# Fewer embedding tables looked up by one-hot matmul, more of them gathered: a recommender tower on one core

### What does this kernel compute?

```python
e = jnp.stack([tbl_0[ids[:, 0]], ..., tbl_38[ids[:, 38]]], axis=1)   # 512 x 39 x 32
p = e[:, ROW, :]                                                     # the 741 pairs i < j
q = e[:, COL, :]
z = jnp.einsum('bpc,apc,bpa->bp', p, w, q)                           # 512 x 741
h = jnp.concatenate([z, dense_ctx], axis=1)                          # 512 x 757
h = jnp.maximum(h @ W_top1 + b_top1, 0.0)                            # 512 x 512
h = jnp.maximum(h @ W_top2 + b_top2, 0.0)                            # 512 x 256
return h @ W_top3                                                    # 512 x 1
```

### What does the change do?

Block 4 is gathered and no longer looked up: three sets of four tables stay, seven blocks are gathered, in the order 2, 4, 5, 6, 7, 8, 9. The ids of sets 0 and 1 are spread ahead of all look-ups, those of set 2 between look-ups of set 1. `TURN_LEAD` goes from 2 to 1, and some steps ahead of a turn or at a block's end leave out their fill; later steps make two. Two of the layer-1 parts of the fifth chunk are no longer staged through `spare_ps` (4 fills fewer) but begun in the ring's PSUM, where the last chunk is added (`begin`). The matrix that spreads the ids comes as 12x12 and is broadcast.

```diff
-KINDS = ["look", "look", "gather", "look", "look", "gather", "gather", "gather", "gather", "gather"]
+KINDS = ["look", "look", "gather", "look", "gather", "gather", "gather", "gather", "gather", "gather"]
-SET_ROWS = [1000, 1000, 1250, 1250]
+SET_ROWS = [1000, 1000, 1250]
...
-FILLS = [("fill", m, c, half) for c in range(Z_CHUNKS - 1) for m in range(M1) for half in range(HALVES)]
-
-TURN_LEAD = 2
+
+BEGUN = 2
+PARTS = [(m, c) for c in range(Z_CHUNKS - 1) for m in range(M1) if c < Z_CHUNKS - 2 or m >= BEGUN]
+FILLS = [("fill", m, c, half) for m, c in PARTS for half in range(HALVES)]
+
+TURN_LEAD = 1
...
     spread(0, 1, 2)
-    look(0, 2)
+    steps.append(("warm", 4))
     spread(3)
-    for h in range(4, 2 * len(LOOK_BLOCKS)):
-        look(0, 1)
-        spread(h)
-    look(0, SET_CHUNKS[0] - looked[0])
+    look(0, 8)
     steps.append(("dense",))
     group(0, 0)
-    look(1, 8)
+    for h in range(4, 2 * len(LOOK_BLOCKS)):
+        look(1, 1)
+        spread(h)
+    look(1, SET_CHUNKS[1] - looked[1])
     group(1, 0)
...
-    for k in range(4):
-        if k:
-            look(3, 2)
-        group(3, k)
-        look(3, 1)
     for n in range(LOOK_BLOCKS[-1], BLOCKS):
...
-            ahead = sum(len(g) == 2 for g in GROUPS[LAST_BLOCK]) - 1 - k if n == LAST_BLOCK else LANES
-            fill(last, 2 if len(FILLS) - filled[0] > ahead + 1 and n == LAST_BLOCK else 1)
+            if k == len(pairs) - 2 - TURN_LEAD and turned[0] < n + 1 < BLOCKS and filled[0] % HALVES == 0:
+                continue
+
+            left = len(pairs) - 1 - k
+            room = 2 * left if n == LAST_BLOCK else left + 2 * len(pairs) - TURN_LEAD - 4
+            if len(GROUPS[n]) > len(pairs) and k == len(pairs) - 1 and steps[-2][0] == "sum":
+                continue
+            fill(last, 2 if n >= LAST_BLOCK - 1 and len(FILLS) - filled[0] > room + 1 else 1)
+    steps.extend(FILLS[filled[0]:])
+    steps.append(("begin", 0))
     while summed[0] < ROUNDS:
         steps.append(("sum", summed[0]))
         summed[0] += 1
-    steps.extend(FILLS[filled[0]:])
+    for m in range(1, BEGUN):
+        steps.append(("begin", m))
...
+            def begin(m):
+                c = Z_CHUNKS - 2
+                pe.wait_ge(z_kept, c + 1)
+                pe.wait_ge(multiplied, hidden1_units[m] + 1)
+                nc.tensor.matmul(hidden1_ps[m], w1_sb[:, c, LANES * m:LANES * (m + 1)], z_sb[:, c, :],
+                                 start=True, stop=False)
...
             for m in range(M1):
                 nc.tensor.matmul(hidden1_ps[m], w1_sb[:, c, LANES * m:LANES * (m + 1)], z_sb[:, c, :],
-                                 start=True, stop=True).then_inc(hidden1_made, 1)
+                                 start=m >= BEGUN, stop=True).then_inc(hidden1_made, 1)
```

More of the change, by code:

```diff
@@ L216 @@
 ENTRY = {entry: p for p, entry in enumerate(ENTRIES)}
-assert sum(step[0] == "fill" for step in STEPS) == HALVES * M1 * (Z_CHUNKS - 1)
+assert [step for step in STEPS if step[0] == "fill"] == FILLS
 def ends_part(step):
@@ L282, in build @@
         narrow_ids_sb = z_flat[0:LOOKED_UP, 2 * BATCH:2 * BATCH + BATCH // 2].bitcast(f16)
-        spreading_sb = z_flat[0:LOOKED_UP, 3 * BATCH:3 * BATCH + LOOKED_UP * LANES // 2].bitcast(f16).rearrange(
-            "p (i m) -> p i m", m=LANES)
+        spreading_sb = z_flat[0:LOOKED_UP, 3 * BATCH:3 * BATCH + LOOKED_UP // 2].bitcast(f16)
         warming_sb = rows_flat[:, (len(GATHER_BLOCKS) - 1) * BATCH:len(GATHER_BLOCKS) * BATCH].bitcast(bf16)
@@ L289, in build @@
         spare_ps = psum("spare_ps", [LANES, BATCH])
-        hidden1_ps = [u_ps[:, m // 2, m % 2, :] for m in range(M1)]
-        hidden2_ps = [u_ps[:, RING - 1, m, :] for m in range(M2)]
+        hidden1_units = [UNITS - RING + m // 2 for m in range(M1)]
+        hidden1_ps = [u_ps[:, ENTRY["unit", k] % RING, m % 2, :] for m, k in enumerate(hidden1_units)]
+        hidden2_ps = [u_ps[:, ENTRY["unit", UNITS - 1] % RING, n, :] for n in range(M2)]
         y_ps = spare_ps[:, 0:LANES]
@@ L360, in build @@
         TAIL_LOADS = 4 * 16
-        PARTS = M1 * (Z_CHUNKS - 1)
+        ADDED_PARTS = len(PARTS) - M1
         block = stack.enter_context(nc.Block())
@@ L378, in _ @@
             pool.wait_ge(partials_kept, M1)
-            for k in range(PARTS - M1):
-                m = k % M1
+            for k, (m, c) in enumerate(PARTS[M1:]):
                 pool.wait_ge(parts_staged, k + 1)
-                if k >= M1:
-                    pool.wait_ge(parts_added, k - M1 + 1)
+                if c > 1:
+                    pool.wait_ge(parts_added, PARTS.index((m, c - 1)) - M1 + 1)
                 pool.tensor_tensor(partial_sb[:, m, :], stage(k), partial_sb[:, m, :], ALU.add).then_inc(parts_added, 1)
@@ L392, in _ @@
             sp.dma_start(short_ids_sb, short_ids).then_inc(short_ids_loaded, 16)
+            sp.dma_start(spreading_sb, spreading).then_inc(spreading_loaded, 16)
             sp.dma_start(ids_sb[:], ids).then_inc(ids_loaded, 16)
-            sp.dma_start(spreading_sb, spreading).then_inc(spreading_loaded, 16)
             load_w(0)
@@ L422, in keep_part @@
             def keep_part(m, c):
-                act.wait_ge(partials_made, M1 * c + m + 1)
+                act.wait_ge(partials_made, PARTS.index((m, c)) + 1)
                 if c == 0:
@@ L428, in keep_part @@
                     return
-                k = M1 * (c - 1) + m
+                k = PARTS.index((m, c)) - M1
                 if k >= STAGE_SLOTS:
@@ L535, in _ @@
                         multiply(k)
-            dve.wait_ge(parts_added, PARTS - M1)
+            dve.wait_ge(parts_added, ADDED_PARTS)
             for m in range(M1):
@@ L555, in wait_for_slot @@
                     return
-                kind, k = ENTRIES[p - RING][:2]
+                kind, k, *half = ENTRIES[p - RING]
                 if kind == "unit":
@@ L559, in wait_for_slot @@
                 elif kind == "ids":
-                    pe.wait_ge(ids_halved, p - RING + 1)
+                    pe.wait_ge(ids_halved, 2 * k + half[0] + 1)
                 else:
@@ L576, in wait_for_spare @@
                 else:
-                    pe.wait_ge(parts_staged, M1 * (before[2] - 1) + before[1] + 1)
+                    pe.wait_ge(parts_staged, PARTS.index(before[1:]) - M1 + 1)
             def warm_up(count):
@@ L592, in spread_ids @@
                     item = QUAD * s + 2 * h + half
-                    last = nc.tensor.matmul(u_ps[:, p % RING, half, :], spreading_sb[:, item, :], narrow_ids_sb,
+                    last = nc.tensor.matmul(u_ps[:, p % RING, half, :], spreading_sb[:, item:item + 1].broadcast_to([LOOKED_UP, LANES]), narrow_ids_sb,
                                             start=True, stop=True)
@@ L680, in _ @@
             pe.wait_ge(warming_cleared, 1)
-            warm_up(8)
-            for step in STEPS:
-                if step == ("look", 0, 0):
-                    warm_up(4).then_inc(warmed, 1)
-                if step[0] == "ids":
+            warm_up(7)
+            def begin(m):
[4 more added lines that the diff above has]
+                                 start=True, stop=False)
+            for step in STEPS:
+                if step[0] == "warm":
+                    warm_up(step[1]).then_inc(warmed, 1)
+                elif step[0] == "begin":
+                    begin(step[1])
+                elif step[0] == "ids":
                     spread_ids(step[1], step[2])
@@ L712, in _ @@
                         last.then_inc(hidden2_made, 1)
-            pe.wait_ge(parts_staged, PARTS - M1)
+            pe.wait_ge(parts_staged, ADDED_PARTS)
             for n in range(M2):
@@ L791 @@
         "placing": placing,
-        "spreading": np.repeat(np.eye(LOOKED_UP, dtype=np.float16)[:, :, None], LANES, axis=2),
+        "spreading": np.eye(LOOKED_UP, dtype=np.float16),
     }
```

### What does the profiler show before the change?

How to read it: one execution, slowest core, us unless ns; L and a number is a source line. 1 busy time by engine, 2 the same in 40 slices (tenths; PEclk the granted TensorE clock), 3 DMA queues, 4 the chain that set the end, 5 groups by cost and what they waited for, 6 DMA issues and landing times.

```text
span 188.1 us, 3814 instructions
## 1 busy us (share of the span) xinstructions
PE 176.4 (94%) x1620; PEld 56.6 (30%) x1620; DVE 150.3 (80%) x146; ACT 36.8 (20%) x55; POOL 112.9 (60%) x112
## 2 busy tenths in 40 slices
PE   6899995996899899999999999999999999999994
PEld 2222332341243222332223232233223223234440
DVE  3587799999999689798999889999998866775500
ACT  2518302000100120120212021112115121122503
POOL 0678777878878777777777777789320232535200
PEclk9999999999999999999999999999999999999999
DMA  6999940100000010110000100110000000000000
GB/s 192 368 354 402 394 133 10 14 14 13 13 16 14 11 17 13 15 14 14 14 14 14 17 14 11 17 14 0 2 3 0 3 0 0 3 0 0 5 0 0
DMA packets 6793, 10.13 MB, mean 54 GB/s; under 512 B 2676, under 2 KB 5192, under 8 KB 6648
## 3 DMA queue, kind: packets, MB, share of 16 engines
q1 hardware_dynamic: 3112, 6.00, 8.9%
q0 software_dynamic: 2944, 1.51, 5.1%
q10 hardware_dynamic: 720, 2.37, 3.6%
HBM read 9.88 MB, written 0.00 MB: 53 GB/s over the span
## 4 chain that ended last, share of the span: by engine, by line
PE 81%; DVE 12%; DMA 2%; issue 2%; ACT 1%; SPq 0%; DVEq 0%
PE u_ps L642 28%; PE z_ps L658 23%; PE spare_ps L675 9%; PE spare_ps L605 8%; DVE product_sb L511 6%; DVE one_hot_sb L499 5%; PE u_ps L709 4%; PE u_ps L593 3%; DMA z_sb<-in_spreading 2%; PE u_ps L703 2%; PE spare_ps L621 2%; DVE rest_sb L484 1%; PE z_ps L549 1%; PE spare_ps L581 1%; ACT e_sb L443 1%
## 5 line engine op out<-in xcount | busy, mean ns | idle before, releaser
L511 DVE TENSOR_TENSOR product_sb<-u_ps,e_sb 128x1024 f32<-128x1024 f32 x95 | 111.7, 1218 | 16.7 <-PE u_ps L642 16.4
L374 POOL DMA_INDIRECT rows_sb<-in_tbl,ids_sb x92 | 92.4, 1004 | 32.7 <-issue 27.7
L642 PE MATMUL u_ps<-e_sb,w_sb 32*128 32x512 f32 (+2 forms) x368 | 59.9, 638 | 3.7 <-ACT e_sb L443 2.4
L658 PE MATMUL z_ps<-product_sb,summing_sb 128*32 128x512 f32 x380 | 50.3, 603 | 0.0
L499 DVE TENSOR_SCALAR one_hot_sb<-half_ids_sb,row_marks_sb 128x2048 bf16<-128x2048 f16 x36 | 25.6, 756 | 4.1 <-ACT half_ids_sb L418 2.1
L642 PEld LDWEIGHTS u_ps<-e_sb,w_sb 32*128 32x128 f32 (+2 forms) x368 | 17.1, 183 | 27.7 <-DVE product_sb L511 17.9
L675 PE MATMUL spare_ps<-z_sb,w_sb 128*32 128x256 f32 x320 | 23.7, 379 | 0.0
L384 POOL TENSOR_TENSOR partial_sb<-rest_sb,partial_sb 128x512 f32<-128x512 f32 x6 | 7.7, 1276 | 20.8 <-ACT rest_sb L432 20.8
L658 PEld LDWEIGHTS z_ps<-product_sb,summing_sb 128*32 128x32 f32 x380 | 8.0, 108 | 35.3 <-DVE product_sb L511 22.0
L384 POOL TENSOR_TENSOR partial_sb<-table_sb,partial_sb 128x512 f32<-128x512 f32 x10 | 12.6, 1276 | 9.2 <-ACT table_sb L432 9.1
L605 PE MATMUL spare_ps<-one_hot_sb,table_sb 128*32 128x512 bf16 x144 | 14.8, 397 | 2.8 <-DVE one_hot_sb L499 2.7
(11 more groups left out here) (36 smaller groups left out, 72.0 us busy)
## 6 DMA issues: line engine op xcount, KB each, us to landing
w_sb<-in_w SPq DMA_DIRECT2D x1, 1536.0 KB, 11.6
rows_sb<-in_tbl,ids_sb POOLq DMA_INDIRECT x92, 2.4
table_sb<-in_set ACTq DMA_DIRECT2D x2, 640.0 KB, 7.3
table_sb<-in_set ACTq DMA_DIRECT2D x2, 512.0 KB, 4.3
w_sb<-in_w_slabs SPq DMA_DIRECT2D x1, 640.0 KB, 16.5
w_sb<-in_w_slabs SPq DMA_DIRECT2D x1, 576.0 KB, 15.2
w_sb<-in_w_slabs SPq DMA_DIRECT2D x1, 512.0 KB, 14.3
w_sb<-in_w SPq DMA_DIRECT2D x1, 512.0 KB
```

What stands on the lines that cost most here:

```text
L374: pool.indirect_dma_start(rows_sb[:, g, t, q, :], None, tables[k], bass.IndirectOffsetOnAxis(ap=ids_sb[:, t, k:k + 1], axis=0),).then_inc( ...
L511: dve.tensor_tensor(product_sb[:, k % PRODUCT_SLOTS], u_ps[:, ENTRY["unit", k] % RING], factor, ALU.mult).then_inc(multiplied, 1)
L642: last = nc.tensor.matmul(u_ps[:, ENTRY["unit", k] % RING, half, :], w_sb[row:row + rows, slab, :], moving, start=True, stop=True, tile_po ...
L658: last = nc.tensor.matmul(z_ps[DIM * group:DIM * (group + 1), :], summing_sb[:, DIM - row:2 * DIM - row], product_sb[:, (t // 2) % PRODUCT ...
```

### What were the times without the change?

| | before |
|---|---|
| device time, median of 3 runs | 191.59 us (191.12 to 197.66) |
| the profiled execution's own time | 189.86 us |
| its span in the trace | 188.1 us |
| TensorE busy (PE) | 176.4 us, 94% |
| VectorE busy (DVE) | 150.3 us, 80% |
| GpSimd busy (POOL) | 112.9 us, 60% |
| ScalarE busy (ACT) | 36.8 us, 20% |

### What did the forecast say?

Bound before: VectorE until about 49 us, then TensorE; after, GpSimd's gathers up to block 8's turn. That turn 8.4 to 9.9 us later, plus 1 to 2 us behind it, gave 201 us, range 196 to 205.

### Did it help?

Slower: a run takes 10.3% more time than it did.

| | before | after |
|---|---|---|
| device time, median | 191.36 us (190.61 to 197.66, 4 runs) | 208.49 us (208.34 to 208.68, 4 runs) |
| ratio to before, 95% interval | | 1.103 (1.096 to 1.109) |
| span of the profiled execution | 188.1 us | 206.6 us |
| block 8's turn on TensorE begins at | 122.1 us | 131.6 us |
| from there to the end of the span | 66.0 us | 75.0 us |

The kernel is 9 to 10% slower, and its 208.49 us lie beyond the range of 196 to 205. The last two lines of the table divide the 18.5 us of the two spans: 9.5 us are lost up to the turn of block 8, 9.0 us behind it.

What follows compares the result with a forecast made beforehand.

Steps and rivals of the forecast that it cites:

- Saved work: Look-ups, one-hots and table split of the fourth set, off TensorE and VectorE: alone, block 4 comes 13 to 17 us earlier.
- The gathers as the new bound: GpSimd, one gather every 1.25 us: 16 more ahead of blocks 5 to 9 put block 8's turn at 130.5 to 132 us.
- The rival it named: Gathers start earlier, block 8 lands near 126 us, later fills hide in waits: about 193 us; within 2% had 0.09.
- The work behind that turn: From block 8's turn to the span's end: 66 us as before, plus 1 to 2 us for fills and begun parts.

### Why the prediction named one cause and missed the other

**What made the kernel slower.** Two things of about equal size. The gathers of one more block, issued 1.25 us apart by GpSimd, bring every later block 20 us later, where block 8's rows had lain ready only some 10 us ahead of its turn (complete near 112 us, turned at 122.1); its turn now comes at 131.6. And the new order of the layer-1 half parts behind the turn of block 8 takes 75.0 us where 66.0 sufficed. With the fourth set gathered and the old order kept, the kernel took 198.3 us, against 191.4 before the change and 208.5 after it.

**Saved work: true, but over-sized.** The prediction said that the look-ups taken out would, alone, bring block 4 forward by 13 to 17 us. Without the 16 extra gathers (block 4's rows by plain loads, whatever the ids) block 4's first contraction began at 54.5 us instead of 64.1, 9.6 us earlier. The savings of TensorE and VectorE (6.5 and 9.6 us by its rows) were added as if each counted in full: with the look-ups gone from between the units, TensorE waits 0.40 us a step for VectorE's multiplications there. That kernel took 188.3 us, 1.3% less than before the change.

**The gathers as the new bound: right.** It said that block 8 would be turned at 130.5 to 132 us instead of 122.1, after waits at the turns of blocks 5 to 8. The turn came at 131.6 us, after waits of 8.2, 3.3, 0.9 and 0.8 us. In three kernels with the same gathers (the half parts paired evenly, TensorE kept busy, the old order), it came at 130.1 to 131.5 us. The rival it named, in which block 8's rows land near 126 us, did not come about. The reading that carried this was the cadence of GpSimd (0.94 us busy, 0.30 us gap) times a count, not its busy share of 60%, which looks like slack. By the Trainium skill ("DMA: Bandwidth & Descriptors", section "Issuing engine by pattern") indirect transfers are GpSimd's. The trace agrees: all 108 stand on its queue, those of the block moved from TensorE with them.

**The work behind that turn: the step that failed.** It said that from the turn on the work "is what it was, 66 us to the end of the span", and 1 to 2 us more for two half fills and two begun parts. Its terms add up to 201 to 203.5 us, so the 201 that it gave was their low end. The work behind the turn measured 75.0 us, 9.0 more. The count of 26 half fills, instead of 24, was right. What was missed is where they stand: which two meet in one step, and what bounds the step. A step (two units contracted, one sum) with no half part or one takes 2.54 us, which VectorE's two multiplications nearly fill (2.36 us busy); with both halves of one part 2.93 us; with the second half of one part and the first of the next 3.85 us, as TensorE then waits 0.72 us for ScalarE to empty the one accumulator and loses 0.2 us more around the wait. The half part that stands alone at the end of block 7 is a first half, so the pairs in block 8 are all of the last kind: six such steps instead of one-fill steps are 6 x 1.31 = 7.9 us. The turn of block 9, pushed to the end of block 8 by the same odd count, adds 1.0 us, and the end of the list with its begun parts 1.3 us; 1.2 us come back in block 9, which has fewer fills, and in the tail. That is the 9.0. Making the pairs even, by leaving one fill out of block 7, gave 5.1 us back (203.4 us), and 70.35 us stood behind the turn. The 4.4 us that then remain above 66 are five steps with two half parts, a last pair behind all units (1.7 us, one such wait in it) and the begun parts; so the 1 to 2 us were too few even without the six waits. Going back to the old order gave all of it: 65.95 us behind the turn.

**A rival that looks strong and is not.** After the change the granted clock of TensorE is at a mean of 0.933, with stretches of 0.66 and 0.67 behind the waits, where 12 matmuls of contraction take 4.05 us instead of 2.20. With TensorE kept busy at its waits the clock was 0.992 and the time 206.8 us instead of 208.5; of these 1.65 us about 1.2 us are an earlier arrival of the gathers. Nor do the four executions after the change follow the clock: 206.2 to 206.9 us at 0.933 to 0.967, the longest at the highest. Time lost to the lower clock ahead of a turn that waits for rows is time that would have been waited, and behind the turn of block 8, where 9.0 us are lost, the clock is 1.00. Where little waiting was left it did show: with the pairs made even, the contraction behind the turn of block 7 took 3.80 us instead of 2.20, and TensorE reached the turn of block 8 at 131.45 us, 1 us after its rows (last gather issued at 128.1 us, 2.4 us to land). The Trainium skill ("TensorE: Matmul & The Clock Gate", section "HAM oscillation — how this bites in real kernels") counts half of the time at the lower level as extra time. By that rule, as an estimate, a mean of 0.933 over 206.6 us would have cost 13.8 us. The measurement decides: at most 1.65 us for this change, as the waits behind the slow stretches took up the rest.

**What stays open.** Each kernel's profile shows one execution. In the kernel after the change and its four variants the first gather starts between 5.3 and 7.1 us, when the ids have landed, with the same loads ahead, and this moves the turn of block 8 by 1 to 1.5 us. So the split of the loss between the gathers and the order is no finer than that (9.5 and 9.0 us by the turn of block 8, 7.9 and 10.6 by the kernel with the old order). Why the ids land late was not tried.

### What carries over to other kernels?

When work moves from a busy engine to one at 60%, multiply the receiving engine's cadence, gaps included, by the new count, and hold the arrival of each piece against the time at which it is consumed; how early the pieces are today is all the delay that goes unnoticed, here some 10 of 20 us.

When pieces of filler work are moved in a fixed list, price the step they land in, not the pieces: here a half part cost nothing alone in a step, 0.39 us as the second of its own part, and 1.31 us as the first of the next.

Here a low clock behind waits was mostly a symptom, as the next wait was for something else; test it by keeping the engine busy before counting it as a loss.

### What did the runs show of the hardware?

The gathers are not all alike: most take 0.94 us, some 1.34 us and more. GpSimd and VectorE in the timeline of the kernel after:

```profile
42.42 1.34 POOL L381 DMA_INDIRECT rows_sb<-in_tbl,ids_sb  x1 [0.30 <-issue]
44.06 1.05 POOL L381 DMA_INDIRECT rows_sb<-in_tbl,ids_sb  x1 [0.30 <-issue]
45.42 0.94 POOL L381 DMA_INDIRECT rows_sb<-in_tbl,ids_sb  x1 [0.30 <-issue]
...
40.63 2.35 DVE L517 TENSOR_TENSOR product_sb<-u_ps,e_sb 128x1024 f32<-128x1024 f32 x2
42.90 1.41 DVE L505 TENSOR_SCALAR one_hot_sb<-half_ids_sb,row_marks_sb 128x2048 bf16<-128x2048 f16 x2
44.38 1.23 DVE L517 TENSOR_TENSOR product_sb<-u_ps,e_sb 128x1024 f32<-128x1024 f32 x1
```

The gather that ran into VectorE's one-hots took 1.34 us; beside its multiplications out of PSUM it took 0.94. With 26 one-hots instead of 36 the mean of all gathers went from 1004 to 975 ns (to 981 with the 92 gathers of before). The Trainium skill ("SBUF — State Buffer", section "SBUF: two separate sides") tells of a port pair that VectorE's faster modes and GpSimd's writing of descriptors exclude each other from. The trace agrees in which gathers are long; no run took the one-hots alone away, so this is a reading and not shown.
